# A two-block transformer kernel: attention and MLP outputs produced with tokens on the partitions, gates spread by token

**Profiler page.** One profiled execution on the slowest core, in us unless ns is written; L12 is line 12 of the kernel. 1 busy time (PEld: TensorE's weight loads), 2 busy tenths in 40 slices (PEclk: granted clock), 3 DMA queues, 4 the chain that ended last, 5 costly groups with the idle time before them and its releaser, 6 DMA issues.

```text
span 87.9 us, 3550 instructions
## 1 busy us (share of the span) xinstructions
PE 80.9 (92%) x1462; PEld 61.6 (70%) x1462; DVE 69.2 (79%) x215; ACT 44.5 (51%) x94; POOL 38.6 (44%) x65
## 2 busy tenths in 40 slices
PE   5979799999989999999999999999999598999960
PEld 5958586785859578887887975786865284686730
DVE  5399987696998999769845978799999889767160
ACT  4300818974670594162594889396940470431600
POOL 7337456140466272439740451812409118687000
PEclk9999999999999999999999999999999999999997
DMA  1999611021211000000000020110111000000303
GB/s 23 348 309 310 250 34 40 12 58 34 58 24 34 17 7 0 0 0 7 0 4 0 0 57 18 30 45 17 45 50 41 0 7 4 0 0 7 109 11 119
DMA packets 3712, 4.68 MB, mean 53 GB/s; under 512 B 752, under 2 KB 3184, under 8 KB 3696
## 3 DMA queue, kind: packets, MB, share of 16 engines
q1 hardware_dynamic: 3552, 4.33, 15.7%
q10 hardware_dynamic: 144, 0.12, 0.4%
HBM read 2.74 MB, written 0.52 MB: 37 GB/s over the span
## 4 chain that ended last, share of the span: by engine, by line
PE 80%; DVE 6%; DMA 3%; issue 3%; POOL 3%; ACT 2%; DVEq 0%; POOLq 0%
PE work L793 13%; PE work L801 12%; PE slot L723 10%; PE slot L743 9%; PE work L696 9%; PE work L679 9%; PE work L761 6%; PE work L782 5%; PE work L706 4%; DMA x_tok<-x_dram 3%; PE work L673 3%; ACT masked_T L451 2%; DVE x_tok L629 1%; POOL x_hat L414 1%; DVE stats L533 1%
## 5 line engine op out<-in xcount | busy, mean ns | idle before, releaser
L484 ACT ACTIVATE hidden<-work,vec 128x256 f32<-128x256 f32 x24 | 10.8, 473 | 15.3 <-PE work L793 15.3
L407 POOL TENSOR_TENSOR rstd<-mean_var,half_neg 128x2 f32<-128x2 f32 x16 | 11.1, 699 | 14.0 <-DVE mean_var L538 13.7
L430 POOL TENSOR_TENSOR x_mod<-x_mod,ada 128x256 f32<-128x256 f32 x16 | 9.9, 616 | 14.0 <-DVE x_mod L555 14.0
L422 POOL TENSOR_TENSOR diag<-vec,row_max 128x512 f32<-128x512 f32 x8 | 8.4, 1049 | 12.8 <-DVE row_max L564 12.8
L793 PE MATMUL work<-x_mod,w 128*128 128x256 f32 x48 | 13.5, 393 | 0.1
L621 DVE SCALAR_TENSOR_TENSOR gated<-work,vec,ada 128x256 f32<-128x256 f32 x16 | 7.6, 478 | 5.0 <-PE work L801 4.4
L801 PE MATMUL work<-hidden,w 128*128 128x256 f32 x48 | 11.5, 380 | 0.0
L723 PE MATMUL slot<-masked_T,plain_T 32*32 32x128 f32 x512 | 10.7, 274 | 0.3 <-ACT probs_T L469 0.3
L451 ACT ACTIVATE masked_T<-work,vec 128x256 f32<-128x256 f32 x16 | 6.3, 489 | 8.9 <-PE work L696 8.9
L793 PEld LDWEIGHTS work<-x_mod,w 128*128 128x128 f32 x48 | 8.2, 189 | 2.2 <-issue 0.8
L743 PE MATMUL slot<-diag,one_quad 32*32 32x256 f32 x128 | 8.9, 381 | 0.9 <-issue 0.9
(11 more groups left out here) (60 smaller groups left out, 137.0 us busy)
## 6 DMA issues: line engine op xcount, KB each, us to landing
v_own<-v_tok SPq DMA_DIRECT2D x32, 36.0 KB, 2.3
w<-weights_dram SPq DMA_DIRECT2D x2, 384.0 KB, 5.1
w<-weights_dram SPq DMA_DIRECT2D x1, 576.0 KB, 6.0
x_tok<-x_dram SPq DMA_DIRECT2D x4, 128.0 KB, 3.4
out_dram<-x_tok SPq DMA_DIRECT2D x4, 128.0 KB, 2.1
w<-weights_dram SPq DMA_DIRECT2D x2, 192.0 KB, 5.1
w<-weights_dram SPq DMA_DIRECT2D x1, 320.0 KB, 6.8
vec<-vectors_dram ACTq DMA_DIRECT2D x1, 118.0 KB, 3.1
```

The source lines that it names most:

```text
L407: pool.tensor_tensor(rstd[:, c], mean_var[:, c, :, 1], half_neg[:], ALU.pow).then_inc(rstd_ready, 1)
L422: pool.tensor_tensor(diag[:, c, pair].rearrange("p (n q) -> p n q", q=SEQ), eye.unsqueeze(1).broadcast_to([P, PAIR * CT * HPG, SEQ]), row_ ...
L430: pool.tensor_tensor(by_seq(x_mod[:, c]), by_seq(x_mod[:, c]), ada_of(layer, 3 * part + SHIFT, c), ALU.add).then_inc(mod_ready, 1)
L484: act.activation(hidden[:, c, f], bank_of("ff1", layer, c, f)[:, 0:CW], GELU[layer], bias=column(B_FF1[layer] + f)).then_inc(act_taken, 1)
```

**Old kernel.**

| what | value |
|---|---|
| time, median of 3 runs | 89.89 us (89.77 to 91.74) |
| profiled execution | 89.69 us, its span in the profile 87.9 us |
| TensorE (PE) busy | 80.9 us, 92% |
| VectorE (DVE) busy | 69.2 us, 79% |
| ScalarE (ACT) busy | 44.5 us, 51% |
| GpSimd (POOL) busy | 38.6 us, 44% |
| DMA moved | 4.68 MB |
| mean granted TensorE clock | 0.994 of full |

**Computes.**

```python
ada = silu(c) @ Wada + bada
shift_msa, scale_msa, gate_msa, shift_mlp, scale_mlp, gate_mlp = split(ada, 6)
h = ln(x) * (1 + scale_msa) + shift_msa
q, k, v = h @ Wq, h @ Wk, h @ Wv            # 16 heads of 8; block 1 adds bq, bk, bv
a = softmax(scale * q @ k.T) @ v            # within each sequence of 32 tokens
x = x + gate_msa * (a @ Wo + bo)
h2 = ln(x) * (1 + scale_mlp) + shift_mlp
x = x + gate_mlp * (gelu(h2 @ W1 + b1) @ W2 + b2)   # FF is 512 in block 0, 256 in block 1
```

**Patch.**

- The projection and the second MLP product take the activations as the stationary operand, tile by tile, so that their result has tokens on the partitions; the turn of the gated tiles and its 32 transposes go away.
- Gates are therefore needed by token. One product for each block ("rows_of") gives both gates with sequences on the partitions, VectorE adds the gates' bias ("rows_add"), POOL multiplies gate by output bias ("rows_gain"), and 8 DMAs for each block ("spread") copy the 32 rows of 512 values to 32 tokens each.
- POOL adds gate times bias to x_tok before the product comes ("base", 16 times); VectorE multiplies the product by the gate (a tensor_tensor in place of scalar_tensor_tensor), and the sum into x_tok is made by VectorE 9 times and by POOL 7 times (RES_POOL).
- POOL normalises 7 chunk-halves, among them three of the first halves, instead of 8; the negated mean goes away.
- The modulation products have two columns of vectors instead of three; two small preparations move to POOL, one clearing to ScalarE; the layout of attention's result in PSUM in block 1 changes; 8 warming products instead of 11.
- All places in the order are new. WINDOWS allows another choice of the turned pair for each chunk, but the choice is unchanged, so the weights are too.

```diff
-TURNED = ((0,), (0,))
-ON_PE = ()
+TURNED = (
+    (0, 0, 0), (0, 1, 0), (0, 2, 0), (0, 3, 0), (1, 0, 0), (1, 1, 0), (1, 2, 0), (1, 3, 0),
+)
 ON_POOL = (
-    (0, 0, 1), (0, 1, 1), (0, 2, 1), (0, 3, 1), (1, 0, 1), (1, 1, 1), (1, 2, 1), (1, 3, 1),
+    (0, 0, 1), (0, 2, 1), (1, 0, 1), (1, 1, 1), (1, 2, 0), (1, 2, 1), (1, 3, 0),
+)
+RES_POOL = (
+    (0, 0, 0), (0, 1, 0), (0, 2, 0), (0, 2, 1), (1, 1, 0), (1, 1, 1), (1, 2, 0),
 )
 
...
-        "gate": {0: (19.87, 26.21, 31.93, 32.75), 1: (34.72, 39.45, 44.28, 49.72)},
-        "turn_gate": {0: (21.18, 26.8, 32.54, 36.69), 1: (35.8, 40.04, 47.32, 50.37)},
-        "res": {0: (21.72, 27.88, 33.12, 37.42), 1: (36.24, 40.59, 47.77, 51.22)},
...
-        "hat_pool": {1: (24.62, 30.65, 35.41, 39.86)},
...
+        "rows_of": {0: (6.24,)},
+        "rows_add": {0: (7.31,)},
+        "rows_gain": {0: (9.02,)},
+        "spread": {0: (9.44, 13.13, 14.34, 15.54)},
...
+        "base": {0: (14.52, 18.22, 19.42, 20.62), 1: (26.78, 31.01, 35.9, 39.47)},
...
+        "gate": {0: (19.25, 25.02, 31.26, 35.5), 1: (33.36, 37.72, 42.42, 48.75)},
+        "res_pool": {0: (20.02, 25.6, 31.84), 1: (None, None, 43)},
+        "hat_pool": {1: (23.42, None, 34.3)},
...
+        "res": {0: (None, None, None, 36.21), 1: (33.88, 38.43, None, 49.27)},
...
-        "gate": {0: (60.36, 66.2, 69.56, 72.23), 1: (75.87, 76.97, 80.5, 81.36)},
-        "turn_gate": {0: (61.02, 66.99, 70.13, 72.8), 1: (76.98, 77.89, 81.15, 81.93)},
-        "res": {0: (61.78, 67.52, 70.61, 73.24), 1: (77.67, 78.34, 81.73, 82.38)},
...
-        "hat_pool": {1: (65.25, 70.24, 73.83, 75.69)},
...
+        "rows_of": {0: (20.92,)},
+        "rows_add": {0: (21.46,)},
+        "rows_gain": {0: (22.22,)},
+        "spread": {0: (28.74, 26.34, 27.54, 22.64)},
...
+        "base": {0: (37.25, 41.59, 46.23, 53.21), 1: (63.73, 67.68, 72.4, 73.58)},
...
+        "gate": {0: (57.46, 62.54, 67.79, 69.86), 1: (71.79, 73.36, 76.91, 77.79)},
+        "res": {0: (57.98, None, None, 70.39), 1: (73.02, None, 77.43, 78.31)},
+        "hat_pool": {0: (None, None, 45.25, 51.33), 1: (61.15, 66.22, 70.69)},
...
+        "res_pool": {0: (None, 63.13, 68.37), 1: (None, 74.83)},
...
 WARM = {
-    ('masked', 0, 0, 0): 5, ('turn_hat', 0, 2, 0): 2, ('turn_gate', 1, 2, 0): 4,
+    ('masked', 0, 0, 0): 3, ('pv', 1, 3, 0): 3, ('proj', 1, 2, 0): 2,
 }
...
-          "turn_rows": "rows", "proj": "gate", "ff2": "gate", "turn_gate": "res"}
+READER = {"masked": "mask", "plain": "copy", "v": "copy_v", "ff1": "gelu", "cond": "ada", "rows_of": "rows_add",
+          "turn_hat": "mod", "pv": "norm", "turn_rows": "rows", "proj": "gate", "ff2": "gate"}
...
@@ -343,6 +385,19 @@
         def by_seq(ap):
             return ap.rearrange("p (s k) -> p s k", k=SEQ)
 
+        def rows_of_tokens(layer, chunk, at):
+            return by_token[:, layer, CT * chunk:CT * (chunk + 1), at:at + P]
+
+        def by_tile(ap):
+            return ap.rearrange("p (t f) -> p t f", f=P)
+
+        def wait_for_x(engine, layer, part, c):
+
+            if (layer, c, part) in RES_POOL:
+                engine.wait_ge(pool_x_updated, nth("res_pool", layer, c, part))
+            else:
+                engine.wait_ge(x_updated, nth("res", layer, c, part))
+
         def ada_of(layer, which, chunk):
             v = ada[:, layer, which, CSEQ * chunk:CSEQ * (chunk + 1)]
...
             chunks_in(2, CHUNKS)
+            sp.dma_start(b_rows[:].rearrange("p l n -> p (l n)"), rows).then_inc(rows_in, 16)
             sp.dma_start(w[0][:, W_O:], weights0[:, W_O:]).then_inc(w_rest_in[0], 16)
...
                     sp.dma_start(v_own[rows, c, b], v_tok[rows, c]).then_inc(v_moved[c], 16)
 
+            def spread(layer, c, _):
+
+                sp.wait_ge(rows_ready, nth("rows_add", layer, 0))
+                sp.wait_ge(added_ready, nth("rows_gain", layer, 0))
+                for t in range(CT * c, CT * (c + 1)):
+                    src = gates[SEQ_PER_TILE * t:SEQ_PER_TILE * (t + 1), layer]
+                    sp.dma_start(by_token[:, layer, t], src.unsqueeze(1).broadcast_to([SEQ_PER_TILE, SEQ, ROW_COLS])).then_inc(
+                        spread_in[layer][c], 16)
+
             def store(_, c, __):
-                sp.wait_ge(x_updated, nth("res", 1, c, 1))
+                wait_for_x(sp, 1, 1, c)
                 sp.dma_start(out[:, CW * c:CW * (c + 1)],
                              x_tok[:, CT * c:CT * (c + 1), :].rearrange("p t f -> p (t f)")).then_inc(out_done, 16)
 
...
             for c in range(2):
                 pool.memset(v_own[:, c], 0.0).then_inc(v_zeroed, 1)
+            pool.memset(b_ada1[:], 0.0).then_inc(ones_ready, 1)
+            pool.wait_ge(ones_ready, 1)
+            pool.memset(b_ada1[:, :, SCALE::3], 1.0).then_inc(ones_ready, 1)
             pool.wait_ge(exponent_ready, 1)
+
+            def constants(_, __, ___):
+
+                pool.wait_ge(vec_in, 16)
+                pool.wait_ge(ones_ready, 2)
+                pool.tensor_tensor(b_ada1[:].rearrange("p l n -> p (l n)"), b_ada1[:].rearrange("p l n -> p (l n)"),
+                                   vec[:, BIAS0:BIAS0 + 12], ALU.add).then_inc(consts_ready, 1)
+                pool.tensor_tensor(b_masked[:], vec[:, MASK0:MASK0 + HPG].unsqueeze(1).broadcast_to([P, 4, HPG]),
+                                   vec[:, B_QK:B_QK + 4].unsqueeze(2).broadcast_to([P, 4, HPG]),
+                                   ALU.mult).then_inc(bias_ready, 1)
+
+            def rows_gain(layer, _, __):
+
+                pool.wait_ge(rows_ready, nth("rows_add", layer, 0))
+                pool.tensor_tensor(gates[:, layer, ROWS_ADD:], gates[:, layer, ROWS_ADA:ROWS_ADD],
+                                   b_rows[:, layer, ROWS_ADD:], ALU.mult).then_inc(added_ready, 1)
+
+            def base(layer, c, part):
+
+                pool.wait_ge(spread_in[layer][c], 16 * CT)
+                if (layer, c, part) in ON_POOL:
+                    pool.wait_ge(pool_hat_ready, nth("hat_pool", layer, c, part))
+                else:
+                    pool.wait_ge(hat_ready, nth("hat", layer, c, part))
+                tokens = x_tok[:, CT * c:CT * (c + 1)]
+                pool.tensor_tensor(tokens, tokens, rows_of_tokens(layer, c, ROWS_ADD + P * part),
+                                   ALU.add).then_inc(base_ready, 1)
+
+            def res(layer, c, part):
+
+                pool.wait_ge(base_ready, nth("base", layer, c, part))
+                pool.wait_ge(dve_taken, dve_nth("gate", layer, c, part))
+                tokens = x_tok[:, CT * c:CT * (c + 1)]
+                pool.tensor_tensor(tokens, tokens, by_tile(gated[:, c]), ALU.add).then_inc(pool_x_updated, 1)
 
             def rstd_power(layer, c, part):
 
@@ -408,11 +510,10 @@
 
             def hat(layer, c, part):
 
-                pool.wait_ge(neg_ready, nth("neg", layer, c, part))
                 pool.wait_ge(rstd_ready, nth("rstd", layer, c, part))
                 for t in range(CT):
-                    last = pool.tensor_scalar(x_hat[:, c, t], x_tok[:, CT * c + t], mean_neg[:, c, t:t + 1],
-                                              rstd[:, c, t:t + 1], ALU.add, ALU.mult)
+                    last = pool.tensor_scalar(x_hat[:, c, t], x_tok[:, CT * c + t], mean_var[:, c, t, 0:1],
+                                              rstd[:, c, t:t + 1], ALU.subtract, ALU.mult)
                 last.then_inc(pool_hat_ready, 1)
 
...
             act.activation(e_cond[:], vec[:, COND0:COND0 + BATCH], ACT.Exp, scale=-1.0).then_inc(exp_cond, 1)
+            act.activation(v_own[:, CHUNKS - 1].rearrange("p b t h w -> p (b t h w)").rearrange("p (n f) -> p n f", f=P),
+                           idle[:].unsqueeze(1).broadcast_to([P, SEQ_PER_TILE * CT * HEADS * VW // P, P]),
+                           ACT.Identity).then_inc(v_zeroed, 1)
...
+            def ada_vectors(layer, c, part):
+                which = slice(3 * part, 3 * part + 2)
                 dve.wait_ge(consts_ready, 1)
-                dve.tensor_scalar(b_ada1[:, :, SCALE::3], b_ada1[:, :, SCALE::3], 1.0,
-                                  None, ALU.add).then_inc(consts_ready, 1)
-
-            def ada_vectors(layer, c, part):
-                which = slice(3 * part, 3 * part + 3)
-                dve.wait_ge(consts_ready, 2)
                 dve.wait_ge(vec_ready, vec_nth("cond", layer, c, part))
                 dve.tensor_tensor(ada[:, layer, which],
-                                  bank_of("cond", layer, c, part)[:, 0:3 * BATCH].rearrange("p (n b) -> p n b", b=BATCH),
-                                  b_ada1[:, layer, which].unsqueeze(2).broadcast_to([P, 3, BATCH]),
+                                  bank_of("cond", layer, c, part)[:, 0:2 * BATCH].rearrange("p (n b) -> p n b", b=BATCH),
+                                  b_ada1[:, layer, which].unsqueeze(2).broadcast_to([P, 2, BATCH]),
                                   ALU.add).then_inc(dve_taken, 1)
+
+            def rows_add(layer, c, _):
+
```

(214 more changed lines are left out.)

186 lines of the change are left out of this document (55 added, 131 removed).

**Effect.** The edit cost 113.8% of the run time.

The changed kernel took 192.64 us (192.29 to 193.04), the kernel before 90.81 us beside it: a ratio of 2.138, 95% interval 2.123 to 2.153.

What follows compares the result with a forecast made beforehand. TensorE was taken to set the span, busy 80.9 of 87.9 us, with VectorE second. Savings of 4.5 us on TensorE and 0.5 at the end, less about 1.3 of POOL waits, gave 89.9 - 3.7 = 86.2 us, range 83.6 to 89.2.

Steps and rivals of the forecast that it cites:

- the price of spreading: Gate-copying DMAs: 2.1 MB per block, for block 0 an estimated 7 us more of full queue, done before the first gate is wanted.
- The slower case: Spreads delay moves of v, POOL's longer line delays shifts; TensorE idles some 6 us more than saved, 92 us; slower chance 0.10.
- The saving on TensorE: TensorE's busy time, 80.9 us before, was to fall by 3 to 6.5 us, say 4.5.
- The split second MLP product: On TensorE, 96 records of 128 columns replace 48 of 256: 15.3 us instead of 11.5, so up to 3.8 us back.
- the 6.3 us for the transposes: Busy time of the 32 transposes of gated tiles, all counted as leaving TensorE.
- new waits on POOL: About 1.3 us lost; POOL's 23 more sums at 0.616 us each add 14 us to 38.6, which still fits.
- The 0.5 us that the missing turn was to save: At the kernel's end, gating, turning and adding take 0.49, 0.42 and 0.42 us; without the turn about 0.5 us goes.

**Why the prediction was wrong.**

The forecast was 86.2 us, 3.7 us less than before; measured were 192.64 us. The main cause of the outcome are the 16 DMAs that spread the gates: with their readers reading resident weights instead, and all else as changed, the kernel without them took 90.9 us.

**The step that failed: the price of spreading.** The prediction put 2.1 MB for each block at the 310 GB/s of the weight loads, 7 us of a full queue, done before the first gate is wanted, and so at nothing in its sum. Block 0's spreads took from 11.2 to 75.8 us, 32 GB/s, and 26 GB/s in long stretches of it. Bytes were counted right, but the rate of another access pattern was borrowed. A weight load reads long rows for 128 partitions; a spread reads four rows, on four neighbouring partitions, 32 times each. Two things stand out in the traces, of which runs tested the second alone:

- *Few engines.* The DMA engines' share was 0.23 to 0.24 of 16 while spreads ran, that is 3.7 to 3.8 engines. The number of engines was changed in no run, and a late stretch with the same share moved 58 GB/s, so it is not what held the rate at 26.
- *Neighbouring rows.* With the four rows 8 partitions apart, and the DMAs otherwise the same, the rate rose from 26 to 110 GB/s and the kernel's time fell from 192.64 to 114.98 us. So what slowed the spreads was reading from neighbouring partitions; by what mechanism was not shown.

**The slower case that the prediction named had one mechanism right and its size wrong.** It said that spreading would hold up the moves of v in the same queue, that POOL's longer line would delay the shifts, and that TensorE would idle 6 us more than it saves, 92 us. (92 is the forecast plus 6; 6 us on top of the time before would be 95.9.) With spreads that nobody reads or waits for, the moves of v alone brought the kernel to 174.9 us (TensorE waited 75.6 us for v). The second way was not named: with the moves of v on ScalarE's queue, POOL waited 82.3 us for gates and the kernel took 176.4 us. The two ways cover each other, so that removing either returns only 16 to 18 of the 103 us.

**The clock is a consequence.** The granted clock was 0.731 over the span, 0.994 before; it was 0.895 with the rows apart and 1.0 in the execution of 90.90 us without spreads. From 44 to 50 us, where TensorE ran nothing, it was 0.50, and from 34 to 42 us, where it was busy for 7.32 of 8.00 us, 0.59. That fits TensorE's busy time of 89.4 us in place of 79.5 without spreads: about 10 us, of a loss of some 100. How much of these 10 us the time shows was not tested.

**The saving on TensorE was mis-sized too.** The prediction let 4.5 us leave TensorE. Without spreads, and with POOL's normalising in its old form, its busy time was 79.4 us, 1.5 less than the 80.9 before; in the kernel without spreads and without POOL's 16 sums, which has the same products, it was even 81.3. The split second MLP product cost 0.5 us (12.0 for 11.5), less than the 3.8 us allowed, so that wasn't it. The number that misled was the 6.3 us for the transposes: a group's busy time counts stretches in which other groups run too. By the records of the trace before, TensorE ran nothing but these transposes in only 2.4 of the 6.3 us. The groups of TensorE add up to 94.7 us before and to 91.0 us in the run with 79.4, 3.7 less, while the engine's own busy time fell by 1.5. In the chain of waits of before (start us, us, what), a pair of transposes that ran without a break took 0.22 to 0.23 us:

```profile
76.20 0.23 PE work L679 x2
...
80.92 0.22 PE work L679 x2
```

At that price 16 pairs would be worth about 3.5 us there, as an estimate. The time shows less still: with 1.5 us less of busy time TensorE's idle time rose from 7.0 to 8.0 us, and the span of the profiled execution fell by 0.5, from 87.9 to 87.4 us.

**What POOL gave back.** The prediction expected some 1.3 us of new waits on POOL, from 23 additional sums at 0.616 us each. They took 0.73 us each, but 16 of them cost nothing: without these, and without spreads, the kernel took 90.9 to 92.1 us. The other seven were not tested. What cost was a detail that the prediction passed over. The change lets POOL subtract the mean where it had added a negated one, and the instruction took 801 ns in place of 447; with the old form back the kernel without spreads went from 90.9 us to between 88.4 and 89.3. So the rest of the change, without its DMAs and without this detail, is level with the kernel before (88.8 to 89.8 us), not 3.7 us faster. Where the rest went is in part to be seen at the end of that kernel. The 0.5 us that the missing turn was to save there did not come: from the gating to the last sum it took 1.84 us, before 1.50. And in the last 17.4 us TensorE idled for 5.2, before for 3.6 in the last 17.9, and most of the chain of waits runs through VectorE and POOL there, where it ran through TensorE before. Whether the new order of the steps causes this was not tested; it stays open.

**What to carry to other kernels.**

Price a DMA by its own pattern, and not by the rate of the big loads: here that was about 310 GB/s, while DMAs that read four rows moved 26 GB/s in long stretches from neighbouring partitions and, with the moves of v, 110 GB/s from partitions 8 apart. Small moves that something waits for shouldn't stand behind a bulk transfer in one queue (TensorE waited 75.6 us for v behind spreads that nobody read), and where two waits cover each other, removing one shows little of its price (16 to 18 of 103 us). When work leaves TensorE, take its worth from the chain of waits rather than from the busy time of its group, and take even that as the most that it can give: here the group had 6.3 us, the chain an estimated 3.5, and the engine's busy time fell by 1.5.

**What was not expected of the hardware.**

- DMAs that each read four neighbouring partitions moved 26 GB/s in long stretches, at 0.23 to 0.24 of the 16 DMA engines; with the four rows 8 partitions apart the rate was 110 GB/s, at 0.32 with the moves of v.
- In a late stretch with nothing but the last of these slow DMAs in the queue, the rate was 58 GB/s at the same 0.24.
- Issuing a DMA, about 0.43 us during the loading, often took some 4 us behind the spreads and once 13.4 us, and SyncE stood for that time.
- On POOL, normalising a 128x128 float32 tile by adding a negated mean took 447 to 454 ns, by subtracting the mean 801 to 807 ns. The old form also reads the mean from another tile, so the operation and the operand are not told apart.
